# An eight-layer linear-attention block with a gated expert branch: norm sums multiplied in two parts, squares in one product, a separate order for layer 7 of 8, and products of zeros on TensorE in the last layer

## The chip, the cores and the metric

One Trainium2 chip, all 8 cores, one launch. Every core runs the same program on its own data and none talks to another. The metric is device microseconds of the slowest core. The inputs are fp32. A matrix product on TensorE (PE) takes either plain fp32 operands, which the trace shows as two matmul records per product, or fp32r operands, which show as one record. VectorE is DVE, ScalarE is ACT, GpSimd is POOL, SyncE is SP.

## The reference, cut to what matters

```python
x = x_in; xn = layernorm(x)                        # x: 2 sequences x 1024 tokens x 128
s = xn
for i in range(8):                                 # 8 layers
    residual = s
    Q  = elu(s @ Wq[i] + bq[i]) + 1                # 128 -> 16 heads x 64
    Kf = elu(s @ Wk[i] + bk[i]) + 1
    V  = s @ Wv[i] + bv[i]
    KV, sumK = sum_tokens(Kf * V), sum_tokens(Kf)
    att = Q * KV / (Q * sumK + 1e-6)
    s = layernorm(gelu(att @ Wo[i] + bo[i]) + residual) * ln1_s[i] + ln1_b[i]
    residual = s
    h = gelu(s @ W1[i] + b1[i])                    # 128 -> 512
    h = gelu(h @ W2[i] + b2[i])                    # 512 -> 128
    s = layernorm(h + residual) * ln2_s[i] + ln2_b[i]
# 32 experts in 8 groups; softmax gate, best 4 groups, best 4 experts of them, and a shared expert
g = silu(sum_e w_e(xn) * expert_e(xn) + shared(xn))
out = x + s * g
```

## The kernel before, in words

Channels lie on the 128 partitions, tokens along the free dimension. The sums over tokens need a whole sequence, so each core computes all 1024 tokens of its sequence in two halves, a and b, of 512 columns; its own 256 tokens come first. The last layer (index 7, `LAST`) computes q and all that follows for those 256 columns alone, as half a. The 1024 projection outputs of q, k and v are 8 blocks of 128 each.

Each engine walks a list of steps written out by hand in order strings: `PE_ORDERS`, `ACT_ORDERS`, `DVE_ORDERS`, `POOL_ORDERS`. Each has three strings: the first layer, a cycle for the layers 1 to 6, and the last layer. `k:3_b` is block 3 of k, half b; a trailing `-` means that the step belongs to the layer before. An engine runs its list strictly in that order; a step waits on semaphores for what it reads, and PE waits before a fill until the bank's former content has been read (`BANK_STEPS` gives each fill one of 8 PSUM banks of 128x512). SP issues the DMAs in a fixed order of its own, each weight buffer being loaded again once its last reader is done.

The steps of a layer, with the lines of the profile:

- Projections `q`, `k`, `v` (L502, L503, L504): three fp32r products each, of weights and state that are each split into a rounded upper part and the remainder (`w_h`, `w_l`, `state_h`, `state_l`). ACT takes the exponential (`exp_q` L669, `exp_k` L660). DVE forms the feature maps (`cut_q` L894, `phi_q` L898, `phi_k` L880) and multiplies k by v with a sum over tokens (`kv` L889).
- `sums`, `mean`, `scale_wo` (DVE) turn the sums over tokens into a scaled Wo (L932); POOL adds it up (`wsum` L789). ACT takes logarithm and exponential of q (`ln_q` L674, `inv_q` L678).
- `out` (PE L543): 8 fp32 products per half, added in one bank. `gelu_y` (ACT L719).
- Norm 1 of each half: `sum1` (DVE L1063, L1066), `centre1` (PE: product with I - 1/128), `square1` (ACT L733), `var1` (PE: product with 1/128), `ln_var1` (ACT L738), `rstd1` (ACT L743), `norm1` (DVE L1097), then `mid_hi` and `mid_lo` (L1103, L1107), the two parts of the normed state.
- `up` (PE L581 to L583: 4 blocks of three fp32r products), `hidden` (ACT L724), `down` (PE L589: 4 fp32 products), `gelu_down` (ACT L728).
- Norm 2 likewise: `sum2` (DVE L1069), `centre2`, `square2`, `var2`, `ln_var2`, `rstd2`, `norm2`, `state_hi`, `state_lo` (L1118), after which the next layer's projections of that half can start.
- POOL scales the next weights (`scale_q`, `scale_k` L768) and subtracts their upper parts (`split_q`, `split_k`, `split_v` L773; `split_up` L781), after DVE has rounded those (`upper_*`, L1128, L1133).

ACT needs a table load (L652, 1.28 us) whenever it goes from logarithms and exponentials to the gelu or back.

`centre` and `var` have two forms, chosen by the pairs (norm, half) in two lists:

```python
        SPLIT_SUMS, SPLIT_SQUARES = [(0, 1), (1, 1)], [(0, 1), (1, 1)]
```

Half a takes one fp32 product (L560, L572). Half b takes two fp32r products (`centre` L556, L557; `var` L568, L569) of two parts that DVE makes beforehand: `upper`, a rounding copy (L1074 for the sums, L1083 for the squares), and `lower`, a subtraction (L1078, L1087).

The expert branch is spread over the layers as filling: the routing (`route`, L822, two small DVE operations each, 35 in all), `pair_up` (PE L599, 4 records of 256 columns), `pair_tanh` (ACT L710), `pair_sigmoid`, `pair_silu`, `pair_product` (DVE L1017, L1021, L1026), `pair_weigh` (L1033), three pairs per layer from layer 1 on, and `experts_out` (PE L616 to L621) in the last layer.

## Time and profile before

| | |
|---|---|
| median of 3 runs | 630.19 us (628.71 to 665.82) |
| the profiled execution's own time | 628.75 us |
| its span on the slowest core | 626.4 us (all cores 625.2 to 626.4) |
| busy share of the span | PE 90%, DVE 80%, ACT 77%, POOL 18% |
| mean granted TensorE clock of that core | 0.968 |
| norm 1 of half a starts (`centre1_a`) | 66.40, 150.93, 230.19, 307.88, 385.58, 461.92, 539.62, 608.24 us |

The profiled execution is 2.3 us longer than its span. The eight starts of `centre1_a` mark the layers: from one to the next it is 84.5, 79.3, 77.7, 77.7, 76.3, 77.7 and 68.6 us. The stretch from `centre1_a` to the first projection of the following layer is called the norm stage below; the stretch from there to the next `centre1_a` the projection stage.

### The profile page before, as it was taken

How to read it: one execution, taken by the hardware profiler on the slowest of the kernel's cores; microseconds unless marked ns; L12 is line 12 of the kernel's file. 1: busy time of each engine (PE TensorE's matmuls, PEld its weight loads, DVE VectorE, ACT ScalarE, POOL GpSimd, SP SyncE). 2: the span in 40 equal slices, each digit the busy share in tenths (PEclk: the TensorE clock that was granted, in tenths of full speed). 3: DMA queues.
4: the chain of work that ended last, by engine and by line, in shares of the span. 5: the costliest groups of instructions: out<-in, count | busy, mean ns of one | idle time of the engine just before them, and what ended most of it. 6: DMA issues, size and time to landing. Idle time of an engine off the chain costs nothing. (4 is left out here: it accounts for less than half of the span.)

```text
span 626.4 us, 7196 instructions; the slowest of 8 cores (625.2 to 626.4 us)
## 1 busy us (share of the span) xinstructions
PE 561.1 (90%) x1922; PEld 360.7 (58%) x1922; DVE 501.7 (80%) x1227; ACT 479.2 (77%) x749; POOL 113.9 (18%) x116
## 2 busy tenths in 40 slices
PE   3899887998899997999889997999979999799964
PEld 1676446763557745676446763577635776367843
DVE  1999588996799966799678996599965999648962
ACT  3579984698586986869868797787977879667664
POOL 0311040004400043100440013400134001341010
PEclk9799997999899998999999999899998999989987
DMA  7250002000005003300023000320003200300000
GB/s 212 91 182 33 0 20 98 2 1 0 1 20 177 1 8 79 107 2 0 9 75 110 2 1 8 93 93 2 1 8 103 83 2 1 127 4 17 2 0 8
DMA packets 15463, 27.89 MB, mean 45 GB/s; under 512 B 2176, under 2 KB 4672, under 8 KB 15168
## 3 DMA queue, kind: packets, MB, share of 16 engines
q1 hardware_dynamic: 14704, 26.52, 13.8%
q10 hardware_dynamic: 720, 0.93, 0.5%
q8 instruction: 15, 0.25, 0.2%
q14 instruction: 24, 0.20, 0.1%
HBM read 27.27 MB, written 0.16 MB: 44 GB/s over the span
## 5 line engine op out<-in xcount | busy, mean ns | idle before, releaser
L660 ACT ACTIVATE phi_k<-bank,bias_k_exp 128x512 int32<-128x512 f32 x128 | 86.7, 688 | 46.2 <-PE bank L504 44.2
L543 PE MATMUL bank<-query,wo_scaled 128*128 128x512 f32 (+1 forms) x240 | 106.1, 582 | 2.6 <-DVE part_kv L889 1.6
L880 DVE SCALAR_TENSOR_TENSOR phi_k<-bank,bias_k,phi_k 128x512 f32<-128x512 f32 x128 | 93.2, 744 | 1.9 <-ACT phi_k L660 1.7
L669 ACT ACTIVATE query<-bank,table_f 128x512 f32<-128x512 f32 (+1 forms) x120 | 79.9, 673 | 14.7 <-PE bank L504 14.3
L889 DVE CUSTOM_DVE_ANT_0 phi_k<-phi_k,bank 128x512 f32<-128x512 f32 x128 | 85.4, 682 | 0.5 <-PE bank L504 0.5
L674 ACT ACTIVATE query<-query,slope 128x512 f32<-128x512 f32 (+1 forms) x120 | 82.3, 707 | 3.9 <-DVE query L898 2.4
L898 DVE SCALAR_TENSOR_TENSOR query<-bank,bias_q,query 128x512 f32<-128x512 f32 (+1 forms) x120 | 84.9, 726 | 0.5
L543 PEld LDWEIGHTS bank<-query,wo_scaled 128*128 128x128 f32 x240 | 44.6, 190 | 46.3 <-issue 35.4
L678 ACT ACTIVATE query<-query 128x512 f32<-128x512 f32 (+1 forms) x120 | 69.9, 615 | 0.3
L789 POOL TENSOR_TENSOR wo_scaled_sum<-wo_scaled 128x512 f32<-128x512 f32 x8 | 11.0, 1373 | 316.1 <-DVE wo_scaled L932 316.1
L652 ACT ACT_TABLE_LOAD x51 | 65.4, 1283 | 0.9
L502 PE MATMUL bank<-state_h,wk_h 128*128 128x512 f32 x128 | 53.4, 417 | 6.9 <-DVE state_l L1118 6.2
L502 PE MATMUL bank<-state_h,wq_h 128*128 128x512 f32 (+1 forms) x120 | 54.8, 457 | 4.7 <-DVE state_l L965 2.5
L894 DVE TENSOR_SCALAR query<-query 128x512 int32<-128x512 f32 (+1 forms) x120 | 55.0, 467 | 0.6 <-ACT query L669 0.6
L589 PE MATMUL bank<-hidden,ff 128*128 128x512 f32 (+1 forms) x120 | 54.1, 585 | 0.0
L502 PE MATMUL bank<-state_h,wv_h 128*128 128x512 f32 x128 | 52.2, 408 | 2.0 <-DVE part_kv L889 1.6
L503 PE MATMUL bank<-state_h,wk_l 128*128 128x512 f32 x128 | 51.4, 401 | 0.0
L504 PE MATMUL bank<-state_l,wk_h 128*128 128x512 f32 x128 | 51.3, 400 | 0.0
L504 PE MATMUL bank<-state_l,wv_h 128*128 128x512 f32 x128 | 50.9, 397 | 0.0
L503 PE MATMUL bank<-state_h,wv_l 128*128 128x512 f32 x128 | 50.8, 397 | 0.0
L503 PE MATMUL bank<-state_h,wq_l 128*128 128x512 f32 (+1 forms) x120 | 47.2, 393 | 0.0
L504 PE MATMUL bank<-state_l,wq_h 128*128 128x512 f32 (+1 forms) x120 | 47.1, 392 | 0.0
(165 smaller groups left out, 993.8 us busy)
## 6 DMA issues: line engine op xcount, KB each, us to landing
raw_v<-in_wqkv SPq DMA_DIRECT2D x16, 256.0 KB, 3.1
wo<-in_wo SPq DMA_DIRECT2D x16, 256.0 KB, 6.0
raw_k<-in_wqkv SPq DMA_DIRECT2D x15, 256.0 KB, 2.9
raw_q<-in_wqkv SPq DMA_DIRECT2D x14, 256.0 KB, 3.8
w<-in_w SPq DMA_DIRECT2D x1, 2176.0 KB, 12.7
up<-in_ff SPq DMA_DIRECT2D x8, 256.0 KB, 5.9
ff<-in_ff SPq DMA_DIRECT2D x8, 256.0 KB, 4.0
spread<-expert_weights SPq DMA_DIRECT2D x16, 128.0 KB
```

The costliest lines, as they stand in the source:

```text
L502: pe.matmul(o, w_h[m][g][:, cols], state_h[:, at], start=True, stop=False)
L503: pe.matmul(o, w_l[m][g][:, cols], state_h[:, at], start=False, stop=False)
L504: pe.matmul(o, w_h[m][g][:, cols], state_l[:, at], start=False, stop=True).then_inc(ready, 1)
L543: pe.matmul(bank_of(kind, 0, h)[:, 0:n], wg[:, b, :], query[u % RING_Q][:, 0:n], start=(b == 0), stop=(b == CB - 1)).then_inc(out_done[h], 1)
L652: sc.preload_act_table_set(table)
L660: sc.activation(phi_k[u % RING_K][:, :].bitcast(I32), bank_of("k", b, h)[:, :], ACT.Exp, scale=1.0 / K_STEPS, bias=bias_ke[:, layer, b:b + ...
L669: sc.activation(query[u % RING_Q][:, 0:n], bank_of("q", b, h)[:, 0:n], ACT.Exp, scale=1.0 / Q_STEPS, bias=table_f[:, layer, 0, b:b + 1]).t ...
L674: sc.activation(query[u % RING_Q][:, 0:n], query[u % RING_Q][:, 0:n], ACT.Ln, bias=1.0, scale=slope[:, b:b + 1]).then_inc(ln_q_done, 1)
L678: sc.activation(query[u % RING_Q][:, 0:n], query[u % RING_Q][:, 0:n], ACT.Exp, scale=-1.0)\
L880: v.scalar_tensor_tensor(out=place[:, :], in0=bank_of("k", b, h)[:, :], scalar=bias_k1[:, layer, b:b + 1], in1=place[:, :].bitcast(I32), o ...
L889: v.tensor_tensor_reduce(place[:, :], place[:, :], bank_of("v", b, h)[:, :], 1.0, 0.0, ALU.mult, ALU.add, part_kv[:, h, b:b + 1]).then_inc ...
L898: v.scalar_tensor_tensor(out=place, in0=bank_of("q", b, h)[:, 0:n], scalar=bias_q1[:, layer, b:b + 1], in1=place.bitcast(I32), op0=ALU.add ...
```

## The change

- `SPLIT_SUMS` takes in half a, so that all `centre` products of layers 0 to 6 are two fp32r products of two parts. `SPLIT_SQUARES` is emptied, so that all `var` products are one fp32 product.
- The last layer's `centre` products stay single. Its `up` products become single fp32 products of the unsplit weights and of a plain copy of the normed state; its `mid_lo` is gone.
- A fourth order string, for layer 6 (`last_but_one`), and new orders for every engine. In them `pair_up:0` moves from the start of a layer into norm 1; `rstd1_a` comes before `square1_b`; the pair steps of DVE come after `sum2_a`; the routing of layer 0 lies in its own norm stage; `upper_up`, `upper_v:1` and both `upper_k` come before `sum1_a`; ACT's first steps are `upper_first:1 upper_first:3` instead of `upper_first:0`.
- New banks for the fills.
- 20 `warm` steps in the last layer's PE order: each is 3 products of a 128x512 tile of zeros with `centre`, whose result nobody reads.

```diff
-        SPLIT_SUMS, SPLIT_SQUARES = [(0, 1), (1, 1)], [(0, 1), (1, 1)]
+        SPLIT_SUMS, SPLIT_SQUARES = [(0, 0), (0, 1), (1, 0), (1, 1)], []
+        WARM_PASSES = 3
...
         PE_ORDERS = ("""
-            up:2_b- up:3_b- centre2_a- down:0_b- var2_a- down:1_b- down:2_b- down:3_b- pair_up:0 turn_weights- k:0_a
-            k:1_a v:0_a q:0_a centre2_b- q:1_a k:2_a k:3_a k:4_a var2_b- q:2_a v:1_a q:3_a k:5_a v:2_a q:4_a k:6_a
...
-            out:5_b out:6_b out:7_b centre1_a pair_up:1 var1_a centre1_b pair_up:2 var1_b up:0_a up:1_a up:2_a up:3_a
-            down:0_a down:1_a down:2_a down:3_a up:0_b up:1_b
+            up:3_b- centre2_a- down:0_b- var2_a- down:1_b- down:2_b- down:3_b- turn_weights- q:0_a k:0_a q:1_a k:1_a
+            centre2_b- q:2_a v:0_a k:2_a var2_b- v:1_a k:3_a k:4_a v:2_a q:3_a v:3_a k:5_a k:6_a k:7_a v:4_a k:0_b
...
+            out:7_b centre1_a pair_up:0 var1_a centre1_b pair_up:1 var1_b pair_up:2 up:0_a up:1_a up:2_a up:3_a
+            down:0_a down:1_a down:2_a down:3_a up:0_b up:1_b up:2_b
...
+            out:0_a out:1_a out:2_a warm:3 out:3_a out:4_a turn_weights- warm:4 out:5_a out:6_a out:7_a const warm:5
+            warm:6 centre1_a warm:7 var1_a warm:8 warm:9 warm:10 up:0_a up:1_a up:2_a down:0_a up:3_a down:1_a
+            down:2_a down:3_a warm:11 centre2_a warm:12 var2_a warm:13 warm:14 warm:15 warm:16 warm:17 warm:18
+            warm:19
...
         DVE_ORDERS = ("""
-            cut_q:7_b phi_q:7_b sum1_a upper_up sum1_b upper1_b lower1_b upper_v:0 upper_q:0 sq_upper1_b norm1_a
-            sq_lower1_b mid_hi_a mid_lo_a norm1_b pair_weigh:1 route:0 upper_q:1 upper_k:0 route:1 pair_sigmoid:1
-            mid_hi_b route:2 pair_weigh:2 mid_lo_b upper_v:1 pair_silu:1 pair_product:1 pair_sigmoid:2 sum2_a
-            upper_k:1
+            scale_wo:1 cut_q:7_b upper_up phi_q:6_b phi_q:7_b route:1 upper_v:1 route:2 bias_y upper_k:0 upper_k:1
+            sum1_a upper1_a lower1_a sum1_b upper1_b upper_q:0 lower1_b norm1_a mid_hi_a mid_lo_a upper_v:0 upper_q:1
+            norm1_b pair_weigh:0 mid_hi_b pair_weigh:1 mid_lo_b pair_sigmoid:0 route:3 route:4 sum2_a upper2_a
+            lower2_a route:5 pair_silu:0 pair_sigmoid:1 route:6 pair_product:0 pair_silu:1 pair_sigmoid:2
+            pair_weigh:2 route:7 pair_product:1 pair_silu:2 route:8 pair_product:2
...
-                    if (k, h) in SPLIT_SUMS:
+                    if (k, h) in SPLIT_SUMS and layer < LAST:
...
+                    if layer == LAST:
+                        if b == 0:
+                            pe.wait_ge(up_in, 16 * LAYERS)
+                            pe.wait_ge(mid_upper[h], LAYERS)
+                        wait_bank(pe, fill)
+                        pe.matmul(o, up[:, cols], state[:, N:N + OWN], start=True, stop=True).then_inc(up_ready[h], 1)
+                        continue
...
+                elif kind == "warm":
+
+                    wait_bank(pe, fill)
+                    for _ in range(WARM_PASSES):
+                        ins = pe.matmul(bank_of(kind, b, None)[:, :], centre[:, :], zeros[:, :], start=True, stop=True)
+                    ins.then_inc(warmed, 1)
```

## Rows read from the trace of the kernel before

**Rows 1.** Busy time of each engine (count), clock and DMA by stage

```profile
66.40:97.53 31.13, 23.76 (x67) 11.71 (x66) 22.57 (x42) 25.25 (x35) 7.48 (x6) 0.96 0.12 30
97.53:150.93 53.40, 52.13 (x182) 35.02 (x183) 46.83 (x124) 42.87 (x70) 2.70 (x3) 0.96 0.06 18
150.93:178.44 27.51, 22.68 (x66) 12.86 (x66) 21.65 (x46) 18.87 (x28) 12.28 (x11) 0.94 0.00 1
...
307.88:334.06 26.18, 22.46 (x65) 12.66 (x65) 17.07 (x31) 17.62 (x27) 12.29 (x11) 0.93 0.28 82
334.06:385.58 51.52, 50.09 (x183) 33.55 (x183) 47.02 (x125) 44.51 (x72) 2.71 (x3) 1.00 0.06 18
385.58:410.38 24.80, 21.15 (x64) 11.33 (x64) 18.08 (x31) 17.51 (x26) 12.88 (x11) 1.00 0.27 76
...
539.62:567.17 27.55, 23.94 (x68) 14.06 (x69) 16.36 (x28) 17.66 (x26) 11.21 (x10) 0.88 0.26 79
...
608.24:626.40 18.16, 8.91 (x28) 6.07 (x28) 3.13 (x7) 8.58 (x14) 0.00 (x0) 0.69 0.02 8
```

**Rows 2.** Timeline of layer 3: start, us, engine, instructions, idle before

```profile
300.04 7.11 PE L543 MATMUL bank<-query,wo_scaled 128*128 128x512 f32 x16
...
335.57 0.39 PE L502 MATMUL bank<-state_h,wv_h 128*128 128x512 f32 x1
335.80 0.40 PE L503 MATMUL bank<-state_h,wv_l 128*128 128x512 f32 x1
```

**Rows 3.** Timeline of layer 3, norm 1

```profile
306.98 0.75 DVE L1063 SCALAR_TENSOR_TENSOR y<-state,table_g,y 128x512 f32<-128x512 f32 x1 [4.12 <-ACT y L719]
...
307.88 1.10 PE L560 MATMUL bank<-y,centre 128*128 128x512 f32 x2 [0.72 <-DVE y L1063]
...
308.15 1.71 POOL L781 TENSOR_TENSOR up_l<-up,up_h 128x512 fp32r<-128x512 f32 x1 [8.47 <-DVE up_h L1133]
308.76 1.37 DVE L1074 CAST part_h<-y 128x512 fp32r<-128x512 f32 x1
...
315.16 0.47 PE L568 MATMUL bank<-part_h,average 128*128 128x512 f32 x1 [2.30 <-DVE part_l L1087]
...
316.30 0.47 PE L581 MATMUL bank<-part_h,up_h 128*128 128x512 f32 x1 [0.44 <-issue]
```

**Rows 4.** Groups by line and shape: busy us, mean ns, idle before

```profile
L1087 DVE TENSOR_TENSOR part_l<-y,part_h 128x512 fp32r<-128x512 f32 x14 | 9.6, 682 | 0.1
...
L1083 DVE CAST part_h<-y 128x512 fp32r<-128x512 f32 x14 | 5.9, 420 | 2.7 <-ACT y L733 2.7
```

**Rows 5.** Timeline of layer 3, norm 2, to layer 4

```profile
324.35 0.69 ACT L728 ACTIVATE y<-bank,table_g 128x512 f32<-128x512 f32 x1 [2.75 <-PE bank L589]
...
325.43 1.37 DVE L1017 TENSOR_SCALAR silu<-silu 128x256 f32<-128x256 f32 x1 [2.94 <-ACT silu L710]
...
327.61 1.10 PE L560 MATMUL bank<-y,centre 128*128 128x512 f32 x2 [0.50 <-DVE y L1069]
...
334.06 0.50 PE L502 MATMUL bank<-state_h,wk_h 128*128 128x512 f32 x1
```

**Rows 6.** PE's timeline: first projections of layers 0 and 1

```profile
20.05 0.80 PE L502 MATMUL bank<-state_h,wq_h 128*128 128x512 f32 x1 [3.82 <-DVE state_l L965]
...
97.53 0.80 PE L502 MATMUL bank<-state_h,wk_h 128*128 128x512 f32 x1 [5.10 <-DVE state_l L1118]
```

**Rows 7.** Timeline of the last layer's end

```profile
608.24 1.19 PE L560 MATMUL bank<-y,centre 128*128 128x256 f32 x2 [1.58 <-DVE y L1063]
...
613.58 0.55 PE L581 MATMUL bank<-part_h,up_h 128*128 128x256 f32 x1 [2.39 <-issue]
...
616.28 2.49 PE L589 MATMUL bank<-hidden,ff 128*128 128x256 f32 x8
...
619.95 0.67 PE L560 MATMUL bank<-y,centre 128*128 128x256 f32 x2 [1.18 <-DVE y L1069]
...
622.35 0.38 ACT L738 ACTIVATE y<-bank 128x256 f32<-128x256 f32 x1
```

More of the change, by code:

```diff
@@ L200, in recurrent_attention_gated_by_experts @@
[L200 to L207 removed]
+            first_centre_a first_average_a first_centre_b first_average_b gate_logits k:0_a k:1_a k:2_a v:0_a q:0_a
@@ L245, in recurrent_attention_gated_by_experts @@
-            phi_q:5_a kv:2_b phi_k:6_b phi_k:7_b cut_q:7_a sums:1 phi_q:6_a cut_q:0_b phi_q:7_a kv:3_b phi_q:0_b
-            kv:4_b kv:5_b mean:0 kv:6_b scale_wo:0 cut_q:1_b kv:7_b cut_q:2_b phi_q:1_b mean:1 cut_q:3_b scale_wo:1
-            cut_q:4_b phi_q:2_b phi_q:3_b logits phi_q:4_b cut_q:5_b phi_q:5_b halve_biases route:0 bias_y sum1_a
-            cut_q:6_b cut_q:7_b phi_q:6_b phi_q:7_b norm1_a mid_hi_a mid_lo_a sum1_b upper1_b lower1_b sq_upper1_b
-            sq_lower1_b norm1_b mid_hi_b mid_lo_b upper_q:1 route:1 upper_k:0 sum2_a upper_v:0 upper_q:0 route:2
@@ L265, in recurrent_attention_gated_by_experts @@
-        """, """
-            norm2_a- state_hi_a- route:3- state_lo_a- pair_silu:2- sum2_b- upper2_b- cut_q:0_a lower2_b- phi_k:0_a
-            phi_q:0_a phi_k:1_a pair_weigh:0 sq_upper2_b- sq_lower2_b- upper_up cut_q:1_a kv:0_a phi_k:2_a
-            pair_product:2- phi_q:1_a kv:1_a phi_k:3_a norm2_b- state_hi_b- cut_q:2_a phi_q:2_a kv:2_a cut_q:3_a
-            phi_k:4_a phi_q:3_a route:6- phi_k:5_a kv:3_a route:4- weight_columns- state_lo_b- gate kv:4_a phi_k:6_a
-            kv:5_a cut_q:4_a phi_k:7_a phi_k:0_b phi_k:1_b phi_q:4_a route:5- kv:6_a phi_k:2_b kv:7_a phi_k:3_b
-            phi_k:4_b sums:0 kv:0_b cut_q:5_a phi_k:5_b kv:1_b phi_q:5_a phi_k:6_b kv:2_b kv:3_b phi_k:7_b kv:4_b
-            mean:0 sums:1 kv:5_b route:7- kv:6_b kv:7_b scale_wo:0 mean:1 cut_q:6_a scale_wo:1 route:8- phi_q:6_a
-            cut_q:7_a phi_q:7_a bias_y sum1_a norm1_a mid_hi_a mid_lo_a sum2_a scale_gate finish
+            centre split_first:1 tables split_first:2 split_first:0 upper_up split_first:3 first_norm_a copy_own
@@ new lines, in recurrent_attention_gated_by_experts @@
+            cut_q:0_b cut_q:1_b phi_q:0_b phi_q:1_b scale_wo:0 kv:6_b cut_q:2_b cut_q:3_b cut_q:4_b phi_q:2_b
+            phi_q:3_b phi_q:4_b kv:7_b cut_q:5_b cut_q:6_b mean:1 scale_wo:1 phi_q:5_b phi_q:6_b cut_q:7_b phi_q:7_b
+            route:0 bias_y sum1_a upper1_a lower1_a sum1_b upper1_b lower1_b route:1 route:2 norm1_a mid_hi_a route:3
+            mid_lo_a route:4 halve_biases route:5 upper_q:0 upper_v:0 route:6 norm1_b upper_k:1 route:7 mid_hi_b
+            upper_q:1 upper_k:0 mid_lo_b route:8 sum2_a upper2_a lower2_a upper_v:1
@@ new lines, in recurrent_attention_gated_by_experts @@
+        """, """
+            pair_product:1- norm2_a- state_hi_a- route:1- state_lo_a- sum2_b- upper2_b- lower2_b- phi_k:0_a phi_k:1_a
+            kv:0_a cut_q:0_a phi_q:0_a phi_k:2_a kv:1_a norm2_b- phi_k:3_a phi_k:4_a kv:2_a state_hi_b- phi_k:5_a
+            cut_q:1_a phi_k:6_a phi_q:1_a kv:3_a state_lo_b- phi_k:7_a pair_weigh:2- pair_weigh:0 kv:4_a phi_k:0_b
+            kv:5_a pair_product:2- cut_q:2_a route:3- phi_q:2_a cut_q:3_a phi_k:1_b phi_q:3_a kv:6_a phi_k:2_b gate
+            phi_k:3_b kv:7_a sums:0 phi_k:4_b phi_k:5_b kv:0_b kv:1_b cut_q:4_a kv:2_b kv:3_b phi_q:4_a kv:4_b mean:0
+            kv:5_b scale_wo:0 phi_k:6_b phi_k:7_b kv:6_b sums:1 kv:7_b route:7- cut_q:5_a pair_sigmoid:2- phi_q:5_a
+            mean:1 pair_silu:2- cut_q:6_a scale_wo:1 cut_q:7_a phi_q:6_a phi_q:7_a bias_y sum1_a norm1_a mid_hi_a
+            sum2_a scale_gate finish
@@ L311, in steps @@
         def steps(orders):
-            first_layer, cycle, last = orders
+            first_layer, cycle, last_but_one, last = orders
             for newest in range(LAYERS):
-                for step in (last if newest == LAST else cycle if newest else first_layer).split():
+                for step in (last if newest == LAST else last_but_one if newest == LAST - 1 else cycle if newest else first_layer).split():
                     kind, b, h, late = parse(step)
```

215 lines of the change are left out of this document (111 added, 104 removed), and 8 rows, old and new, of the table BANK_STEPS.

## The prediction, on record before the result
> **What bounds the kernel now.** I read the spans and clocks of all cores first (within 0.2% of each other, so one core stands for all), then the list of stretches in which PE waits, which repeats from layer to layer, and then cut the run into stages with the busy time of each engine [rows 1]. In a projection stage PE is busy 50.09 of 51.52 us at a granted clock of 1.00, DVE 47.02, ACT 44.51: three nearly full engines, and nothing to win there but by less work. In a norm stage PE is busy 22.5 of 26.2 us at a mean clock of 0.93. Layer 4 has the same norm stage at 1.00, and it takes 24.80 us: the same instructions, 1.38 us less. So of a usual period of 77.7 us the norm stage holds some 3.7 us of PE waits and 1.4 us of half clock (1.2 instead of 2.4 GHz). The stages of layers 0, 1 and 6 are longer still: 31.13, 27.51 and 27.55 us, the last at 0.88.
>
> The timeline of layer 3 shows what ends the waits. PE sits 2.30 us before var1_b, until DVE has made the two parts of the square [rows 3]. Before norm 2, gelu_down_a begins at 324.35 and ends at 325.04, yet its sum is only multiplied at 327.61: DVE, which is strictly in order, stands at a pair step (325.43, 1.37 us) that waits for a tanh [rows 5]. At layer 1's start PE waits 5.10 us, since the routing is ahead of norm2_a on DVE [rows 6].
>
> **Prices.** An fp32r product of 512 columns starts 0.23 us after the one before (335.57 to 335.80); an fp32 product is two records of 7.11/16 = 0.444, thus 0.89 us [rows 2]. A centre in two parts is 0.47 of PE instead of 0.89: 0.42 less. A var in one product is 0.42 more. Per layer two of each change, so PE's sum stays. On DVE the two parts of a tile cost 0.42 + 0.68 = 1.10 us [rows 4]. Two tiles (squares of b) lose them and two tiles (sums of a) get them, so DVE's sum stays too; what changes is which chain they lie in.
>
> **The norm stage of a usual layer (3), step by step.**
> Start: sum1_a ends at 307.73 (306.98 + 0.75) [rows 3]. The copy and the subtraction put centre1_a at about 309.0 instead of 307.88: 1.1 us later. This counts to the projection stage, which ends there. What is queued behind centre1_a on PE (pair_up:0, var1_a) waits with it.
> Up to the first up product: in norm 2 the same chain (centre, square, table load, var, logarithm, exponential, norm, two parts, next product) takes 334.06 - 327.61 = 6.45 us when nothing is in its way [rows 5]; in norm 1 it takes 316.30 - 307.88 = 8.42 [rows 3], since rstd1_a is queued behind square1_b on ACT, and norm1_a and mid_hi_a behind the squares' parts on DVE. The new order takes both away. 6.45 less the 0.42 of the shorter centre makes 6.0, so 309.0 + 6.0 = 315.0. PE has var1_b (0.89) and pair_up:2 ahead of it, which I put at 315.4: 0.9 earlier than 316.30.
> Clock: with three pair_ups in norm 1 and the 2.30 us wait gone, PE's rest before the ups is at most 1 to 2 us at a time, as in layer 4. I take the 1.38 us.
> Sum of norm 2: no pair step stands before sum2_a, which can follow gelu_down_a directly: 1.7 us (326.72 to 325.05, where 326.72 is the end of the pair step's 0.29 us and its wait, 325.43 + 1.37 less the overlap).
> Two parts of that sum: 1.10 later, 0.42 won back on PE: +0.7.
> pair_up:0 no longer covers the wait for state_l before the next layer. It cost nothing there and costs nothing here, because the chain, not PE, ends that stretch; if its cover is needed after all, that is 0.9 us.
> Stage: 26.18 - 1.1 (starts later) - 0.9 - 1.4 - 1.7 + 0.7 = 21.8 us.
> Contention: where POOL works, DVE's copy takes 1.37 instead of 0.42 us: it was issued at 308.76 and ended at 310.13, with a POOL operation from 308.15 to 309.86 [rows 3, 4]. The new orders start POOL's split of up and its scaling earlier, and my walk through them finds POOL free at both copies, by less than 1 us. I add 1.0 for what falls the other way: 22.8 us, with 21.8 and, if both copies are always hit (2 x 0.95) and each subtraction by some 0.3, 24.3 as ends.
>
> The Trainium skill (GPSIMD Engine Reference, section 1, Specifications) says that GpSimd shares its SBUF interfaces with VectorE and contends with instructions in a 2-port mode or with two SBUF inputs. Both added operations are of these kinds. The trace agrees for the copy (1.37 against 0.42). By that rule alone, with POOL at work in every norm stage, the stage would be the 24.3 of the upper end, and the whole some 10 us longer than I sum up below.
>
> **The projection stage.** 51.5 + 1.1 (the later centre1_a) + 0.4 (var2_b in one product) = 53.0. DVE loses the squares' parts of norm 2 b (1.1) and one pair (1.2) here, of 47 us, and gets the rounding of up and three weight halves, most of it at the stage's end, where it idles 4.12 us before sum1_a [rows 3]. The new order of q, k and v I can't price from the trace. From below: 1.4 us of PE's idle time in the stage would vanish; from above: three q ahead of the v in each half, at 1.16 us of DVE (0.42 and 0.74) against 0.70 of PE, is 3 x 0.46 = 1.4 us per half. I take zero.
>
> **Other layers.** Layer 0: its norm stage gets the outs of half b in front of centre1_a (5 x 0.89 = 4.4), then 1.1, then a wait of 0.7 like [rows 3]'s, then 22.8: it ends at 95.4 instead of 97.53, 2.1 less. Layer 1: routing adds 1.0 to 22.8, thus 23.8 against 27.51, 3.7 less; its projection stage of 53.40 starts at half clock, which goes: 53.1, 0.3 less. Layers 2, 3, 5: 3.4 less each, 10.2. Layer 4 had its clock: 2.0 less. Layer 6: 27.55 to 22.8, 4.7 less. Projection stages 2 to 6: 1.5 more each, 7.5. Sum: -2.1 - 3.7 - 0.3 - 10.2 - 2.0 - 4.7 + 7.5 = -15.5.
>
> **The last layer's end.** The granted clock of the last 18.16 us is 0.69 [rows 1]. centre1_a takes 1.19 us, and the same product later at full clock, 0.67 [rows 7]: 0.5 each for centre1 and var1 if the zeros hold the clock up. Twelve up records take 616.28 - 613.58 = 2.7; eight of half width at full clock 8 x 0.22 = 1.8: 0.9 less. The downs' eight records take 2.49, against 1.8: 0.7 less. mid_lo goes: 0.5, taken as two thirds of the 0.75 that such an operation costs at 512 columns. The zeros themselves: a warm step is 3 x 0.23 = 0.7 us, on a product that becomes ready meanwhile; the waits before centre1 (1.58) and up (2.39) hold theirs, warm:7 in front of var1_a may cost 0.1. Behind var2_a stand seven of them. warm:14 is filled into var2_a's bank and waits for ln_var2_a (ends 622.73), and the six from there on need 4.2 us, so PE ends 0.5 us behind the 626.4 at which the output lands now, relative to that chain: +0.6 on the span. Sum: -1.0 - 0.9 - 0.7 - 0.5 + 0.1 + 0.6 = -2.4.
>
> **The start.** The first projection begins at 20.05, at the end of a chain over state_l [rows 6]. The new ACT order puts two weight halves that are still being loaded ahead of the first square, DVE gets a third ahead of first_norm_a, and the first average comes before the second centre. Between -2 (the average's place) and +3 (both waits late); I take +1.
>
> **Sum.** 628.75 - 15.5 - 2.4 + 1.0 = 611.9 us for an execution like the profiled one, which lies 1.4 under the median of 630.19. I forecast 612.
>
> **Rivals.**
> A: No contention, and stages of 21.8 us. Seven stages give 7 us more: 605, and 600 with a better start. For it: POOL idles most of the run (18% busy).
> B: The gain is handed back. The copies of the a sums are hit at each norm (24.3 us), and the clock drops anyway after the new wait before centre1_a: 7 x 1.5 + 1.4 x 4 less what overlaps, some +9: 621. For it: the 1.37 us row, and that the clock is below 1.00 in four of the five norm stages shown [rows 1]. This is no change within 2%.
> C: Slower. The new order of the projections makes DVE the bound: PE, in order, waits for a bank that phi_q or kv has not freed. At 47 of 51.5 us DVE has 4.5 us to give. If each of the seven long stages gets 2.4 us longer, the gain of 17 is gone; at 5 us it is 630 - 17 + 35 = 648, by 2% slower from 4.3 us per stage on. Against it: DVE loses 2.3 us of work there.
> D: The zeros don't hold the clock. Then the end wins only mid_lo and the smaller count of records: 2 us more than forecast, 614. This changes only the small term.
>
> **Chances.** Forecast (606 to 617) 0.50, A 0.12, B (617 to 628) 0.28, C 0.10, of which 0.07 lie above 643 or near; D lies within the forecast. About 2% (12.6 us) is what a measurement of this kernel can tell from no change, so faster means under 617.6: 0.61; same 0.32; slower 0.07. The range holds the forecast, most of A and half of B: 601 to 624.
>
> **What would show it.** In the new profile: stages from centre1_a to the next layer's first projection of 22 to 24 us at a clock near 1.00; no 2.3 us wait before the second var; sum2_a within 0.1 us of gelu_down_a; copies of y at 0.42; projection stages of 53 us with the wait before centre1_a up to 1.8; a first projection of layer 1 at about 95; the last stage at a clock near 1.00 with var products of 0.67; PE as the last engine to end. I am wrong if projection stages exceed 54 us, if copies take 1.3, or if the clock in the norm stages is still 0.93.

## The result and the profile after

The changed kernel takes 596.06 us (median of four runs, 594.88 to 596.74) against 629.55 us for the kernel before beside it: a ratio of 0.947, with an interval of 0.9445 to 0.9496. The forecast was 612 us with a range of 601 to 624. The direction was right, the size was not: 34 us were won where 18 were forecast. The profiled execution took 596.52 us; its slowest core spans 594.8 us against 626.4 before. In some executions two or four cores of a die show a lower granted clock than the others; times and ratios here leave those out unless the text gives the clock, and where a kernel had none without it, one undisturbed core is read.

Stages of the changed kernel, core 5, with the same columns as [rows 1]: the start, layer 0's projections and its norm stage, the norm stage of layer 1, the norm stage of layer 3 and the projection stage of layer 4, both stages of layer 6, and the end from centre1_a of the last layer on.

```profile
0.00:23.31 23.31, 7.56 (x12) 2.50 (x13) 10.05 (x17) 8.40 (x12) 5.28 (x12) 0.96 0.65 182
23.31:73.89 50.58, 50.57 (x178) 34.44 (x179) 43.88 (x122) 40.65 (x67) 5.52 (x11) 0.95 0.27 77
73.89:99.96 26.07, 19.98 (x54) 9.72 (x53) 18.84 (x42) 17.89 (x25) 8.11 (x6) 0.93 0.11 38
...
150.69:172.73 22.04, 20.55 (x67) 11.60 (x67) 19.43 (x39) 18.40 (x28) 9.27 (x7) 1.00 0.01 1
296.41:318.39 21.98, 20.52 (x65) 11.33 (x65) 18.77 (x31) 18.29 (x28) 9.61 (x7) 1.00 0.12 32
318.39:369.20 50.81, 49.96 (x182) 33.64 (x183) 46.76 (x124) 43.57 (x71) 6.19 (x7) 1.00 0.15 47
...
463.96:514.12 50.16, 49.98 (x183) 33.55 (x183) 46.18 (x122) 43.41 (x70) 6.80 (x8) 1.00 0.13 45
514.12:537.18 23.06, 22.11 (x73) 12.76 (x73) 15.22 (x28) 17.96 (x26) 7.50 (x6) 1.00 0.30 89
...
578.22:594.80 16.58, 15.29 (x64) 11.17 (x62) 2.66 (x6) 8.51 (x14) 0.00 (x0) 1.00 0.03 9
```

Read it against [rows 1]. A usual norm stage takes 21.98 us instead of 26.18, and TensorE's granted clock in it is 1.00 instead of 0.93. A projection stage takes 50.81 us instead of 51.52, although its variance is 0.42 us longer and two parts were added ahead of its end. TensorE's time that isn't busy there fell from 1.43 to 0.85 us. Only the first row is worse: the first projection begins at 23.31 us instead of 20.05 [rows 6].

The span, step by step (us; the forecast's steps as it had them; a layer runs from its first projection to the next layer's):

| step | before | after | change | forecast |
|---|---|---|---|---|
| first projection | 20.05 | 23.31 | +3.3 | +1.0 |
| layer 0 | 77.5 | 76.7 | -0.8 | -2.1 |
| layer 1 | 80.9 | 72.8 | -8.1 | -4.0 |
| layers 2, 3, 5, each | 77.8 | 72.8 | -5.0 | -1.9 |
| layer 4 | 76.3 | 72.8 | -3.5 | -0.5 |
| layer 6 | 79.1 | 73.2 | -5.9 | -3.2 |
| last layer | 59.2 | 57.6 | -1.6 | -2.4 |
| sum | 626.4 | 594.8 | -31.6 | -16.9 |

So layers 1 to 6 gave 19.1 us more than forecast, some 3 us each, and the start, layer 0 and the end 4.4 us less; the difference is the missing 14.7. A layer was forecast with a projection stage of 53.0 us and a norm stage of 22.8; it has 50.8 and 22.0.

The timeline of layer 3 around the start of norm 1, where [rows 3] stand for the kernel before; first ScalarE, then VectorE, then TensorE:

```profile
291.86 1.28 ACT L703 ACT_TABLE_LOAD   x1
293.15 0.69 ACT L770 ACTIVATE y<-bank,bias_y 128x512 f32<-128x512 f32 x1
...
293.26 1.15 DVE L1150 CAST wk_h<-raw_k 128x512 fp32r<-128x512 f32 x2 [1.48 <-POOL raw_k L820]
294.33 0.74 DVE L1089 SCALAR_TENSOR_TENSOR y<-state,table_g,y 128x512 f32<-128x512 f32 x1
295.11 0.43 DVE L1100 CAST part_h<-y 128x512 fp32r<-128x512 f32 x1
295.57 0.69 DVE L1104 TENSOR_TENSOR part_l<-y,part_h 128x512 fp32r<-128x512 f32 x1
...
296.41 0.47 PE L594 MATMUL bank<-part_h,centre 128*128 128x512 f32 x1 [0.42 <-DVE part_l L1104]
...
300.94 1.10 PE L610 MATMUL bank<-y,average 128*128 128x512 f32 x2 [0.27 <-ACT y L784]
...
302.55 0.58 PE L626 MATMUL bank<-part_h,up_h 128*128 128x512 f32 x1
```

The step of ScalarE that stands second here, in the kernel before:

```profile
306.26 0.69 ACT L719 ACTIVATE y<-bank,bias_y 128x512 f32<-128x512 f32 x1
```

This is the main reading. In the kernel before, gelu_y_a begins at 306.26, 0.90 us before the out products end (307.88 less the wait of 0.72 is 307.16). In the changed kernel it begins at 293.15, which is 2.84 us before the out products end (296.41 less the wait of 0.42 is 295.99). So the sum and both its parts lie under out products of half b, and TensorE's wait before centre1_a is 0.42 us: shorter than the 0.72 of [rows 3], though 1.10 us of work was put in front of it. The second variance waits 0.27 us instead of 2.30, and the ups follow without a wait.

Norm 2 of the same layer, to answer to [rows 5]:

```profile
308.96 1.38 DVE L1043 TENSOR_SCALAR silu<-silu 128x256 f32<-128x256 f32 x1
310.26 0.74 DVE L1095 SCALAR_TENSOR_TENSOR y<-mid,table_g,y 128x512 f32<-128x512 f32 x1
...
312.34 0.47 PE L594 MATMUL bank<-part_h,centre 128*128 128x512 f32 x1 [0.17 <-ACT hidden L775]
...
318.39 0.50 PE L540 MATMUL bank<-state_h,wq_h 128*128 128x512 f32 x1 [0.90 <-DVE state_l L1140]
```

TensorE waits 0.17 us before centre2_a and 0.90 before the next layer. From centre2_a to there it takes 6.05 us, 0.40 less than in [rows 5].

### The profile page after: what moved, and what is told of

Read it like the earlier page. It is cut to its first block and busy times, and to the rows that moved or that the text cites. A ratio compares the mean times of both kernels' runs of the same rounds, so it can differ in the third digit from the quotient of the medians.

```text
span 594.8 us, 7304 instructions; the slowest of 8 cores (586.4 to 594.8 us)
## 1 busy us (share of the span) xinstructions
PE 559.0 (94%) x1978; PEld 362.7 (61%) x1978; DVE 502.4 (84%) x1225; ACT 474.1 (80%) x747; POOL 114.2 (19%) x116
## 5 line engine op out<-in xcount | busy, mean ns | idle before, releaser
L711 ACT ACTIVATE phi_k<-bank,bias_k_exp 128x512 int32<-128x512 f32 x128 | 87.9, 688 | 37.0 <-PE bank L542 34.6
L581 PE MATMUL bank<-query,wo_scaled 128*128 128x512 f32 (+1 forms) x240 | 103.3, 581 | 0.0
L919 DVE CUSTOM_DVE_ANT_0 phi_k<-phi_k,bank 128x512 f32<-128x512 f32 x128 | 87.0, 683 | 0.5 <-PE bank L542 0.5
L725 ACT ACTIVATE query<-query,slope 128x512 f32<-128x512 f32 (+1 forms) x120 | 84.6, 726 | 1.2 <-DVE query L928 1.1
L841 POOL TENSOR_TENSOR wo_scaled_sum<-wo_scaled 128x512 f32<-128x512 f32 x8 | 12.6, 1579 | 371.9 <-DVE wo_scaled L962 371.9
L729 ACT ACTIVATE query<-query 128x512 f32<-128x512 f32 (+1 forms) x120 | 72.2, 635 | 0.0
L634 PE MATMUL bank<-hidden,ff 128*128 128x512 f32 (+1 forms) x120 | 55.7, 596 | 0.0
L540 PE MATMUL bank<-state_h,wq_h 128*128 128x512 f32 (+1 forms) x120 | 49.1, 409 | 6.7 <-DVE state_l L1140 5.2
L541 PE MATMUL bank<-state_h,wv_l 128*128 128x512 f32 x128 | 50.8, 397 | 0.0
L924 DVE TENSOR_SCALAR query<-query 128x512 int32<-128x512 f32 (+1 forms) x120 | 47.7, 413 | 1.8 <-ACT query L720 1.4
```

The source lines that it names most:

```text
L540: pe.matmul(o, w_h[m][g][:, cols], state_h[:, at], start=True, stop=False)
L541: pe.matmul(o, w_l[m][g][:, cols], state_h[:, at], start=False, stop=False)
L581: pe.matmul(bank_of(kind, 0, h)[:, 0:n], wg[:, b, :], query[u % RING_Q][:, 0:n], start=(b == 0), stop=(b == CB - 1)).then_inc(out_done[h], 1)
L711: sc.activation(phi_k[u % RING_K][:, :].bitcast(I32), bank_of("k", b, h)[:, :], ACT.Exp, scale=1.0 / K_STEPS, bias=bias_ke[:, layer, b:b + ...
L725: sc.activation(query[u % RING_Q][:, 0:n], query[u % RING_Q][:, 0:n], ACT.Ln, bias=1.0, scale=slope[:, b:b + 1]).then_inc(ln_q_done, 1)
L729: sc.activation(query[u % RING_Q][:, 0:n], query[u % RING_Q][:, 0:n], ACT.Exp, scale=-1.0)\
```

## The experiments

Each time is a median. Where a ratio stands, it is to the kernel before on the same chip, with its interval.

**1. The parts of the sums of a, undone.**

```
SPLIT_SUMS = [(0, 1), (1, 1)]        # was all four
VectorE's orders: upper1_a lower1_a upper2_a lower2_a dropped
```

> The changed kernel with the sums of half a again in one fp32 product (no parts of a on VectorE, 1.10 us less there in each norm; each centre of a 0.89 instead of 0.47 us on TensorE). If the forecast was right that the parts of a lie on the path (1.10 us ahead of centre1_a, 0.7 net ahead of centre2_a), this is 7 x (1.10 - 0.42 + 0.7) = about 10 us faster than the changed kernel: 586. If the other reading of the changed kernel's trace is right (gelu_y_a now runs under the out products, TensorE waits only 0.42 us before centre1_a and 0.17 before centre2_a), at most 0.6 us per layer is won and 0.84 of TensorE time is added: 596 to 600.

Measured: 595.52 us, 0.9451 (0.9436 to 0.9467), the same as the changed kernel. The first centre of layer 3, core 2:

```profile
295.43 1.02 PE L598 MATMUL bank<-y,centre 128*128 128x512 f32 x2
```

Without the parts there is no wait before it. A period is 72.5 us, the projection stage 50.22 and the norm stage 22.30. So in this order the parts lengthen the projection stage by 0.59 us, where the forecast charged 1.10, and shorten the norm stage by 0.32. Over the whole kernel they cost nothing that can be told, and bring nothing.

**2. The parts of the squares of b, put back.**

```
SPLIT_SQUARES = [(0, 1), (1, 1)]     # was none
VectorE: sq_upper1_b norm1_a sq_lower1_b mid_hi_a ... cut_q:1_a sq_upper2_b- phi_k:1_a sq_lower2_b-
```

> The changed kernel with the squares of half b again in two parts, their copy and subtraction put where they stood before (around norm1_a, and after the first cuts of the next layer). The forecast's theory: the 2.30 us wait before the second var returns, the half clock with it (1.4), and norm1_a stands behind the copy: about 3.5 us per layer, 620. Rival: most of that wait came from the orders (rstd1_a queued behind square1_b on ScalarE), so only 0.4 to 1.1 us per norm come back and TensorE wins 0.42 twice: 600 to 606.

Measured: 616.49 us, 0.9785 (0.9770 to 0.9799), thus 20.4 us slower than the changed kernel. TensorE's waits of one layer, core 7:

```profile
310.73 0.47 PE L560 MATMUL bank<-part_h,average 128*128 128x512 f32 x1 [1.99 <-DVE part_l L1067]
...
333.90 0.47 PE L560 MATMUL bank<-part_h,average 128*128 128x512 f32 x1 [0.53 <-DVE part_l L1067]
...
335.41 0.50 PE L494 MATMUL bank<-state_h,wv_h 128*128 128x512 f32 x1 [0.81 <-DVE part_kv L873]
```

The forecast's theory holds: the wait before the second var is back with 1.99 us. There are two more in the next layer (0.53 and 0.81), which the kernel before, with the same parts under the old orders, doesn't have. The norm stage is 23.27 us, at times 24.51 with a clock of 0.93, and the projection stage 52.04. Of the edits that were taken back alone, this is the largest.

**3 and 4. The products alone, under the old orders.** First the kernel before with whole squares, then also with the sums of a in parts.

```
SPLIT_SQUARES = []                   # 3; sq_ steps dropped
SPLIT_SUMS = all four                # 4, in addition; upper/lower of a right behind each sum
```

> The kernel before with the squares of half b in one product and nothing else changed. The forecast's theory: the 2.30 us wait before var1_b falls to about 0.4 us and the clock rises in the norm stage, 0.9 to 2.3 us per layer at the first up and up to 1.4 for the clock: 612 to 616. Rival: what held the old norm stage were the orders (pair steps ahead of sum2_a, rstd1_a behind square1_b, the late gelu_y_a), which stay: 1 us per layer or less, 622 to 630.

> The kernel before, with both changes of the products (sums of a in two parts, squares of b in one) but the old orders of steps and no zeros. If parts of a are on the path wherever gelu_y_a starts only 0.89 us ahead of the end of the out products, as in the old orders, this is 7 x 1.4 = 10 us slower than the kernel with whole squares alone: 622 to 632, so that the two edits of the products are worth nothing by themselves and the new orders carry the gain. If the parts are hidden whatever the order, it is equal to the kernel with whole squares alone or up to 4 us faster.

Measured: 620.5 us, 0.9849 (0.9830 to 0.9869), for the first, which lies between its two expectations. For the second, 1.0173 (1.0094 to 1.0252), from two executions: one of 636.7 us, and one of 645.1 us in which two cores had a clock of 0.92. Even the shorter one lies above the 622 to 632 expected. On core 1 of each, whose clock was nearly the same (0.984 and 0.979), the spans are 618.6 and 631.2 us. Waits of layer 3 with whole squares alone, core 1:

```profile
306.48 1.10 PE L560 MATMUL bank<-y,centre 128*128 128x512 f32 x2 [0.72 <-DVE y L1063]
...
314.09 0.47 PE L581 MATMUL bank<-part_h,up_h 128*128 128x512 f32 x1 [1.62 <-issue]
...
324.03 1.10 PE L560 MATMUL bank<-y,centre 128*128 128x512 f32 x2 [0.69 <-DVE y L1069]
```

and with the parts of a too, core 1:

```profile
313.35 0.47 PE L556 MATMUL bank<-part_h,centre 128*128 128x512 f32 x1 [1.91 <-DVE part_l L1078]
...
332.10 0.47 PE L556 MATMUL bank<-part_h,centre 128*128 128x512 f32 x1 [1.87 <-DVE part_l L1078]
```

Here the parts cost what the forecast said they would: 0.72 becomes 1.91, 0.69 becomes 1.87. Whole squares are worth 9.6 us in this order, and both edits together are slower than the kernel before, by 6.6 us in the 636.7 us execution. The price was right, but for another order of the steps.

**5. gelu_y_a later, in the changed kernel.** If the earlier gelu_y_a hides the parts, delaying it must show.

```
+ if h == 0 and 0 < layer < LAST:
+     for spare in (scaled, result):
+         sc.activation(spare[:, :], bank_of("out", 0, h)[:, 0:OWN], ACT.Gelu_apprx_tanh, bias=bias_y[:, 0:1])
  sc.activation(y[:, at], bank_of("out", 0, h)[:, 0:n], ...)
```

> The changed kernel with two further activations of 128x256 (results not used) ahead of gelu_y_a on ScalarE in layers 1 to 6, so that gelu_y_a ends 0.8 to 0.9 us later. In the changed kernel's trace it ends some 0.5 us before VectorE, busy with a rounding, takes up sum1_a. If the early gelu_y_a is what hides the parts of a, the wait ahead of centre1_a grows by 0.3 to 0.4 us per layer and the whole by about 2 us. If gelu_y_a were early enough to spare, the time stays.

Measured: 598.7 us, 0.9508 (0.9491 to 0.9525), beside a control (the changed kernel itself):

> The changed kernel itself, as the control for the three beside it: 596 us where the kernel before takes 630, a ratio of 0.947 to it.

which took 596.14 us, 0.9468 (0.9453 to 0.9483). Core 2 with the later gelu_y_a:

```profile
294.34 0.69 ACT L774 ACTIVATE y<-bank,bias_y 128x512 f32<-128x512 f32 x1
...
295.06 0.75 DVE L1093 SCALAR_TENSOR_TENSOR y<-state,table_g,y 128x512 f32<-128x512 f32 x1 [0.21 <-ACT y L774]
...
297.15 0.47 PE L594 MATMUL bank<-part_h,centre 128*128 128x512 f32 x1 [0.71 <-DVE part_l L1108]
```

gelu_y_a begins 2.10 us before the out products end instead of 2.84 (297.15 less 0.71 is 296.44), thus 0.74 later. The wait before centre1_a grows from 0.42 to 0.71 us in the layers 2 to 5, that before the second variance from 0.27 to 0.56, and the period from 72.8 to 73.1. Some 0.45 us of the delay only fills the time in which VectorE was rounding weights; the rest, 0.29 us, comes back in full. So where gelu_y_a stands against the out products decides how much of the parts is hidden.

**6 to 8. Edits of the norm stage's order, under the old orders.** Experiment 3 plus rstd1_a ahead of square1_b; that plus pair_sigmoid:2 behind sum2_a and the parts of mid b ahead of other steps; that plus the parts of a.

```
ScalarE:  ln_var1_a rstd1_a square1_b ln_var1_b          # was ln_var1_a square1_b rstd1_a ln_var1_b
VectorE:  ... pair_product:1 sum2_a pair_sigmoid:2 ...   # was pair_sigmoid:2 sum2_a
```

> The kernel before with the squares of b in one product (its own time 620.5) and one further edit: in layers 1 to 6, ScalarE computes rstd1_a ahead of square1_b. TensorE waits 1.61 us ahead of the first up there. If that queueing is the cause (the forecast's step for norm 1), the wait falls by 0.6 to 1.2 us and the whole by 4 to 7: 614 to 617. Rival: square1_b, now later, delays var1_b and the chain of b, and the time stays at 619 to 621.

> The same with the step that waits for a tanh (pair_sigmoid:2) moved behind sum2_a on VectorE, and the parts of mid b ahead of the weight roundings and the other pair step. The forecast's step for norm 2 says 1.7 us of the chain per layer; TensorE's own waits there are 0.69 before the second centre and some before the next layer, so 0.7 to 1.7 us per layer, 4 to 10 in all: 606 to 612. Rival: TensorE is the bound behind it and only the 0.69 is given back: 611 to 613.

> The same again with the sums of a in two parts, still with the old order of the projection stage. The question is what hides these parts in the changed kernel. If it is the order of the projection stage, by which gelu_y_a ends earlier, the wait before centre1_a is 1.9 us here as in the kernel with old orders and new parts, and this is 5 to 13 us slower than the kernel with rstd first and pair last. If it is the order of the norm stage, it is within 3 us of it.

These ran on a chip where the kernel before takes 639.84 us and TensorE's mean clock is about 0.94 on all cores. Measured there: 634.6 us, 0.9911 (0.9882 to 0.9941); 632.9, 0.9875 (0.9836 to 0.9913); 641.7, 1.0022 (1.0001 to 1.0044). Each edit of the order is small there, and the parts again cost about 9 us. The last two ran again on another chip:

> The kernel before with whole squares, rstd1_a ahead of square1_b and pair_sigmoid:2 behind sum2_a in layers 1 to 6. Whole squares alone gave a ratio of 0.985 to the kernel before. On the slower chip this one had 0.9875 to the kernel before there. If the two edits remove waits of TensorE (1.61 to about 0.44 us ahead of the first up, 0.69 to 0.4 ahead of the second centre), 6 x 1.5 = 9 us: ratio 0.970. If the slower chip's number holds generally, 0.985 to 0.99.

> The same with the sums of a in parts, under the old order of the projection stage. If the parts lie on the path as long as gelu_y_a is late, they add 1.2 us ahead of centre1_a and 0.4 to 1.2 at the other two centres in each layer: 8 to 16 us over the kernel beside it, a ratio of 0.983 to 0.996. If they are hidden, the same ratio as the one beside it.

Measured: 617.7 us, 0.9835 (0.9806 to 0.9864), and 639.6, 1.0179 (1.0135 to 1.0223). In the second, two cores had a clock of 0.925, the others 0.97 to 0.98, and 1.0179 lies above the 0.983 to 0.996 expected; on core 1 of both the spans are 616.0 and 626.8, a difference of 10.8 us. Both edits of the order together give 2.8 us over experiment 3's 620.5, with intervals that overlap, and not the 9 expected; in the traces the norm stage of layer 3 goes from 24.00 to 23.33 us. The timeline of core 1 in the first of them tells why:

```profile
309.66 0.63 ACT L742 ACTIVATE y<-y 128x512 f32<-128x512 f32 x1
...
309.70 1.36 POOL L767 TENSOR_SCALAR raw_q<-raw_q 128x512 f32<-128x512 f32 x2
...
311.10 0.43 DVE L1127 CAST wq_h<-raw_q 128x512 fp32r<-128x512 f32 x1 [1.08 <-POOL raw_q L767]
311.44 0.74 DVE L1096 SCALAR_TENSOR_TENSOR mid<-bank,table_g,y 128x512 f32<-128x512 f32 x1
...
313.60 0.47 PE L580 MATMUL bank<-part_h,up_h 128*128 128x512 f32 x1 [1.58 <-issue]
```

rstd1_a is done at 310.29, yet norm1_a starts at 311.44, since the rounding of a q weight stands in front of it and waits 1.08 us for GpSimd's scaling. Moving rstd1_a only moved which of two things is late: TensorE's wait before the first up stays at 1.58 us (1.62 in experiment 3; on the slower chip, with rstd1_a moved alone, it is 0.44 us on core 6 and 1.04 on core 3). In the changed kernel that scaling is done at 293.8, before norm 1 begins. That this order is the rest of the gain is read from the traces, not tried by itself. It is the largest piece that no run takes apart: from this kernel to that of experiment 1, which has the same products and the new orders, the period falls from 75.07 to 72.52 us, 1.5 us of it in the projection stage and 1.0 in the norm stage, thus 15 us over layers 1 to 6.

**9. No products of zeros**, in the changed kernel: all warm steps dropped.

> The changed kernel without any product of zeros. The forecast's theory: without them the granted clock of the last 18 us falls back to about 0.7, which lengthens centre1, var1, the ups and the downs by 0.5 + 0.5 + 0.9 + 0.7, less about 1 us by which TensorE outlasts the output now: 597.5 to 599. Rival: the clock stays up without them, since the waits there are short, and only the passes behind the last variance are saved: 594.5 to 596.

Measured: 597.03 us, one run, with nothing to compare beside it; against the changed kernel's 596.1 from other chips that is 1.0 us more, with no interval. What the zeros do is therefore read from the traces. The end, core 5, from centre1_a on:

```profile
577.34:595.30 17.96, 8.89 (x24) 5.93 (x24) 2.65 (x6) 8.60 (x14) 0.00 (x0) 0.76 0.02 7
```

```profile
577.34 0.67 PE L598 MATMUL bank<-y,centre 128*128 128x256 f32 x2 [1.46 <-DVE y L1089]
...
581.58 2.90 PE L620 MATMUL bank<-state,up 128*128 128x256 f32 x6 [2.34 <-issue]
```

and in the changed kernel:

```profile
582.39 1.53 PE L620 MATMUL bank<-state,up 128*128 128x256 f32 x6 [0.28 <-issue]
...
590.12 4.37 PE L642 MATMUL bank<-zeros,centre 128*128 128x512 f32 x18 [0.24 <-ACT y L789]
```

The zeros do hold the clock: 0.76 without them, 1.00 with them. The first ups take 2.90 against 1.53 us; from the first up to gelu_down_a it is 6.26 us (581.58 to 587.84) against 3.75 (582.39 to 586.14). The centre takes 0.67 us even without zeros, so the 1.19 of [rows 7] went by the rest of the change. But zeros also stand behind the last variance, and TensorE, strictly in order, ends at 594.49. In the kernel without zeros the output's transfer is issued at 593.16 and the span ends 2.14 us later; the changed kernel issues it at 591.47, so it would be done at 593.6. Some 1.2 of the 2.5 us are given back.

**10 to 12. The start, the routing, and layer 6's own order.**

```
ScalarE, start:  upper_first:0 first_square_a first_ln_a first_rstd_a upper_first:1 first_square_b ...
                 # was upper_first:1 upper_first:3 first_square_a upper_first:0 ...
VectorE, start:  split_first:0 split_first:2 first_norm_a first_hi_a first_lo_a copy_own split_first:1 ...
                 # was five steps, upper_up among them, ahead of first_norm_a
TensorE, start:  gate_logits behind k:2_a                 # was ahead of k:0_a
VectorE, layer 0: norm1_a mid_hi_a mid_lo_a route:3 ... norm1_b mid_hi_b mid_lo_b route:4 ...
                 # was routes 3 to 6 ahead of norm1_b
layer 6:         the order of layers 2 to 5 on all engines
```

> The changed kernel with another order of the first 25 us: on ScalarE the first square goes ahead of the roundings of weights whose loads end late (8.0 and 12.6 us in the changed kernel's trace), on VectorE the rounding of up and the second halves of the weights go behind the parts of the first tile, and the gate's products go behind the third k. If the late start (first projection at 23.31 instead of 20.05) is this queueing alone, the first projection comes at 15.5 to 18 us and the whole is 5 to 7 us faster: 589 to 591. If something else is due first (a weight's load, or layer 0's later stages, which wait for weights of their own), the gain is 0 to 3 us.

> The changed kernel with the second norm of layer 0 (norm1_b, mid_hi_b, mid_lo_b) ahead of most of the routing steps on VectorE. TensorE waits 2.47 us there before the ups of half b. If the routing in front is the cause, 2 to 2.5 us are won: 593.5 to 594. If the routing steps then come in front of norm 2 of the same layer or of layer 1's first steps, it is handed back: 596.

> The changed kernel with layer 6 in the order of layers 2 to 5 instead of an order of its own. The forecast counted 27.55 to 22.8 us for this stage, but by the usual stage's steps. If the own order gives no more than the usual one, this stage is 22.0 instead of 21.2 and the whole 0.5 to 1.5 us longer: 596.5 to 597.5. If the own order is what took away the 27.55, it is 4 to 5 us longer: 600 to 601.

In the changed kernel these rows answer to the first two, ScalarE at the start and TensorE in layer 0's norm stage:

```profile
12.58 0.63 ACT L752 ACTIVATE wv_h<-raw_v 128x512 fp32r<-128x512 f32 x1 [3.92 <-DMA raw_v<-in_wqkv]
13.12 0.58 ACT L734 ACTIVATE y<-bank 128x512 f32<-128x512 f32 x1
...
84.96 0.50 PE L626 MATMUL bank<-part_h,up_h 128*128 128x512 f32 x1 [2.47 <-DVE mid L1114]
```

The first square stands behind a rounding that waits for its weight, and the up of half b behind norm1_b. Measured against the changed kernel's 596.1 from other chips, thus without an interval: the start 591.08 us, 5.0 less. The first projection begins at 15.70 us on core 0, 7.6 earlier, but layer 0's projection stage takes 53.02 instead of 50.58 us and hands 2.4 of it back. The routing 594.0 (593.51 and 594.48), 2.1 less: on core 5 layer 0's norm stage shrinks from 26.07 to 23.28 us. For layer 6 only single cores can be read; on core 1 its two stages are

```profile
464.48:515.62 51.14, 50.04 (x183) 33.57 (x183) 46.76 (x124) 43.87 (x71) 6.17 (x7) 1.00 0.14 50
515.62:539.30 23.68, 22.53 (x73) 12.60 (x73) 19.30 (x30) 19.19 (x27) 9.57 (x7) 1.00 0.31 98
```

instead of 50.16 and 23.06 us (the 21.2 in the expectation was a misreading). So its own order is worth 1.6 us, and the usual new order brings most of the way down from 27.55.

**13 to 15. Together.** The start, the routing, and the seven steps of zeros behind var2_a dropped; then also VectorE's two roundings of k moved from ahead of sum1_a to ahead of norm1_a.

> The changed kernel with the other order of the start (591.1 by itself), norm1_b of layer 0 ahead of the routing (593.5 by itself) and without the seven steps of zeros behind the last variance, which end some 1.2 us behind the landing of the output. If the three add up: 596.1 - 5.0 - 2.5 - 1.2 = 587.4. If the first two share one wait, 589 to 590.

> The combined kernel (other start, norm1_b of layer 0 ahead of the routing, no zeros behind the last variance), again, beside the changed kernel on one chip. If the three gains of 5.0, 2.5 and 1.2 us add up: 8.7 us under the control, 587.4 where the control takes 596.1.

> The same with VectorE's two roundings of the next layer's k moved from ahead of sum1_a to ahead of norm1_a (layers 1 to 5), where VectorE idles 1.39 us. In the changed kernel's trace they take 1.15 us and hold up sum1_a by 0.5 us, and TensorE waits 0.42 us for the parts. If VectorE's order is what is left of this wait, 5 x 0.42 = 2.1 us are won against the combined kernel. If the weights' chain (splits on GpSimd, loads of the next layer) becomes late by it or meets VectorE's parts of mid, nothing or less.

Measured: 607.0 us on the chip where the kernel before takes 639.84 us, which is 0.949 of it; the changed kernel didn't run there, so this doesn't show the three gains. Beside the control on one chip it takes 587.55 us, 0.9328 (0.9313 to 0.9343), 8.6 us under it. The three gains (5.0 and 2.1 measured, 1.2 worked out above) add up to that within 0.3 us. This version beats both kernels by more than their intervals.

The roundings of k moved: 591.7 us (591.21 and 592.16, no interval), 4 us slower instead of 2.1 faster. Core 7:

```profile
292.22 1.66 POOL L825 TENSOR_TENSOR wq_l<-raw_q,wq_h 128x512 fp32r<-128x512 f32 x1 [4.62 <-DVE wq_h L1150]
...
292.65 2.26 DVE L1150 CAST wk_h<-raw_k 128x512 fp32r<-128x512 f32 x2
...
296.98 0.47 PE L626 MATMUL bank<-part_h,up_h 128*128 128x512 f32 x1 [0.66 <-issue]
```

The wait before centre1_a did go. But VectorE's gap of 1.39 us was no free room: GpSimd splits q in it, and the two roundings take 2.26 us instead of some 0.76 (0.34 to the start of the second and its own 0.42, where GpSimd is idle). norm1_a starts behind them, and TensorE waits before the first up and, with 0.55 us, before centre1_b.

## Why the prediction was wrong

- **The projection stage: this step failed.** It was 51.5 + 1.1 (later centre1_a) + 0.4 = 53.0; it is 50.8. Over the projection stages of layers 1 to 6 this is 14 us. Two terms were wrong, and the stages of layer 3 into layer 4 show them (us, all at a granted clock of 1.00 but the norm stage of the kernel before, at 0.93):

| kernel | norm stage | projection stage |
|---|---|---|
| before | 26.18 | 51.52 |
| old orders, whole squares (3) | 24.00 | 51.77 |
| old orders, whole squares, parts of a (4) | 24.81 | 52.95 |
| new orders, whole squares (1) | 22.30 | 50.22 |
| new orders, whole squares, parts of a (the changed kernel) | 21.98 | 50.81 |
| new orders, parts of a and of the squares (2) | 23.27 | 52.04 |

  The forecast's 53.0 is the stage under the old orders (52.95). The first wrong term is the "0" for the new order of q, k and v, of which the forecast said that it couldn't price it: the new orders take 1.5 us off the stage (51.77 to 50.22); its own bound from below, 1.4 us of idle time, was close to what happened. The second is the 1.1 us for the parts, which are 0.6 in the new orders. They were counted from the end of sum1_a, and its place against the out products was carried over unchanged: in [rows 3] it ends at 307.73, 0.57 us behind the outs' end (307.88 - 0.72). In the changed kernel it ends at 295.07, 0.92 us ahead of that end (295.99). ScalarE is through with the inverses earlier (its table load begins at 291.86, 4.1 us ahead of the outs' end), and gelu_y_a with it. Experiments 1, 4 and 5 show that this place decides. Which of the new orders moves ScalarE forward wasn't tried.
- **The norm stage** was put at 22.8, with 21.8 if nothing collides. It is 21.98: the 1.0 us for collisions was too much by 0.8, with layers 1 (22.04 for 23.8) and 6 (23.06 for 22.8) some 5 us in all. The mechanism was there, at other steps: grouped by shape in the changed kernel (columns as in [rows 4]), the copies of y stand beside the steps of mid:

```profile
L1129 DVE SCALAR_TENSOR_TENSOR part_l<-mid,table_g,part_h 128x512 fp32r<-128x512 f32 x14 | 15.4, 1099 | 0.2
L1125 DVE TENSOR_SCALAR part_h<-mid,table_g 128x512 fp32r<-128x512 f32 x14 | 13.1, 938 | 0.3
L1100 DVE CAST part_h<-y 128x512 fp32r<-128x512 f32 x28 | 12.0, 427 | 1.0
```

  The 28 copies of y take 427 ns, undisturbed. The steps of mid take 938 and 1099 ns in the mean, where undisturbed ones take 0.49 and 0.75 us, and those of half b up to 1.75; half b is needed only after the ups and downs of half a, so that is hidden. The Trainium skill (GPSIMD Engine Reference, section 1, Specifications) says that GpSimd and VectorE share SBUF interfaces. The trace agrees, but the rule falls on other steps than the ones the forecast priced. The copies of y aren't hit, and the 24.3 us stage didn't come.
- **Whole squares** (the 2.30 us wait before the second var) were priced rightly: 0.9 us at the first up and 1.4 of clock were forecast together, and experiment 3 shortens the norm stage by 2.18. The wait is 0.27 now and comes back with 1.99 in experiment 2. In the old orders the parts of norm 2 b held up nothing (the projection stage is 51.52 with them and 51.77 without); under the new orders they would cost 1.2 us there, so whole squares are worth 9.6 us in the one and 20.4 in the other.
- **rstd1_a ahead of square1_b** was named as the cause of the long chain in norm 1. It isn't the only one: with the pair step moved as well, the 1.6 us wait stays in the old order of the rest, because a weight's rounding waits for GpSimd in front of norm1_a. The forecast named the squares' parts there and overlooked that one.
- **The pair step ahead of sum2_a**: TensorE's wait there fell to 0.17 as said, but sum2_a begins 0.36 us behind gelu_down_a all the same, where 0.1 was forecast. gelu_down_a ends at 309.90, and VectorE is busy until 310.26 with a pair step that doesn't wait but takes 1.38 us.
- **The clock in the norm stages**: 1.00, as forecast, in all layers from 1 on.
- **Layers 0 and 1**: layer 0 missed by 1.3 us. Its norm stage takes 26.07 us instead of 22.8, since norm1_b stands behind the routing there (a wait of 2.47 us; moving it gave 2.1); 2.0 us of that came back in a shorter projection stage. Layer 1 gave 8.1 instead of 4.0: 2.4 in the projection stage, by the reasons above, and 1.8 in the norm stage, where the 1.0 us put down for routing didn't come.
- **The start** cost 3.3 us instead of 1.0, a little beyond the forecast's bound of +3: the first square starts at 13.12 us, behind a weight whose load ends at 12.58. The forecast saw this queue and still took the middle of its range.
- **The end** gave 1.6 instead of 2.4 us. The zeros hold the clock and PE ends last, both as said. From centre1_a to the first up it is 1.2 us shorter (forecast 1.4), of which 1.1 came without the zeros too; from there to gelu_down_a 1.5 shorter (1.6), by the zeros (3.75 us, 6.26 without them, 5.23 in the kernel before); and behind it 1.1 longer, where 0.6 was forecast for the seven steps behind var2_a.
- **Rivals.** A, with stages of 21.8 us, was the nearest at 605, and still 9 us too high. Neither condition of B came: the copies of y take 427 ns, and the clock is 1.00. C, that the new projection order makes VectorE the bound, is the opposite of what happened. D didn't come: the zeros hold the clock.

## What to carry to other kernels

What work added ahead of a product costs depends on whether the engine that feeds the product comes early or late: the same 1.1 us of parts cost 1.2 us of projection stage in one order and 0.6 in the other. So a forecast of new instruction orders must first ask where each engine now stands when the stage ends, and charge the added work from there; a term that can't be priced should go into the range and not in as zero. The two edits of the products together cost some 5 to 7 us in the old order of steps; in the new one, taking them back costs 20 us for the squares and nothing for the sums. Before moving steps into an idle gap on VectorE, look whether GpSimd works in it: here it did, and two roundings took three times as long. And filler products behind the last product that the output needs can outlast the output itself, here by 1.2 us.
